# Graph attention on one core: one block of value products a group, the fourth output behind the next queries, the input rounded on ScalarE

**Profiler page.** One profiled execution on the slowest core, in us unless ns is written; L12 is line 12 of the kernel. 1 busy time (PEld: TensorE's weight loads), 2 busy tenths in 40 slices (PEclk: granted clock), 3 DMA queues, 4 the chain that ended last, 5 costly groups with the idle time before them and its releaser, 6 DMA issues.

```text
span 615.6 us, 19088 instructions
## 1 busy us (share of the span) xinstructions
PE 604.9 (98%) x5882; PEld 533.1 (87%) x5882; DVE 556.2 (90%) x2559; ACT 474.3 (77%) x1878; POOL 373.1 (61%) x393
## 2 busy tenths in 40 slices
PE   8989999999999999999999999999999999999995
PEld 7868989898898988989889898988989889898895
DVE  5887998999899999999999989998999999999997
ACT  3988786887778878787787868877688777877891
POOL 3675664746657476583756747466574665837752
PEclk9999999999999999999999999999999999999999
DMA  8220031311303131031310313113031310313102
GB/s 273 95 70 2 13 118 45 119 51 58 113 0 119 51 112 58 0 119 51 119 51 5 118 46 119 51 52 118 0 119 51 109 62 0 119 51 104 53 2 103
DMA packets 30695, 44.99 MB, mean 73 GB/s; under 512 B 1232, under 2 KB 28368, under 8 KB 30672
## 3 DMA queue, kind: packets, MB, share of 16 engines
q1 hardware_dynamic: 30672, 44.70, 21.1%
HBM read 32.11 MB, written 12.58 MB: 73 GB/s over the span
## 4 chain that ended last, share of the span: by engine, by line
PE 92%; DVE 4%; ACT 2%; DMA 1%; issue 1%; SPq 0%; POOLq 0%; POOL 0%; DVEq 0%
PE ps_proj L777 30%; PE ps_proj L797 17%; PE ps_proj L787 16%; PE ps_scores L822 13%; PE ps_scores L813 8%; PE ps_oT L834 8%; DVE neg_logits L473 2%; ACT probs L343 1%; DMA wk_raw<-in_wkT 1%; DVE abs_max L481 0%; DVE row_scale L494 0%; DVE v L523 0%; SPq L189 0%; DVE probs_T L536 0%; ACT q_sb L353 0%
## 5 line engine op out<-in xcount | busy, mean ns | idle before, releaser
L343 ACT ACTIVATE probs<-neg_logits,neg_max 128x128 f32<-128x128 f32 x768 | 300.2, 404 | 96.2 <-DVE neg_max L473 96.2
L270 POOL TENSOR_TENSOR probs<-probs,row_scale 128x512 f32<-128x512 f32 x192 | 203.7, 1065 | 217.8 <-DVE row_scale L494 217.5
L473 DVE CUSTOM_DVE_ANT_0 neg_logits<-ps_scores,neg_adj 128x128 f32<-128x128 f32 x768 | 165.8, 285 | 1.5 <-PE ps_scores L813 1.2
L343 ACT ACTIVATION_READ_ACCUMULATOR probs<-neg_logits,neg_max 128x1 f32 x768 | 154.0, 201 | 0.0
L481 DVE TENSOR_REDUCE abs_max<-neg_logits 128x4 f32<-128x512 f32 x192 | 126.1, 676 | 0.0
L359 ACT COPY probs_T<-ps_scores 128x512 f32<-128x512 f32 x189 | 96.9, 602 | 16.4 <-PE ps_scores L822 16.3
L822 PE MATMUL ps_scores<-ident,probs 128*128 128x128 f32 x768 | 91.8, 273 | 1.8 <-DVE neg_max L473 1.8
L822 PEld LDWEIGHTS ps_scores<-ident,probs 128*128 128x128 f32 x768 | 86.4, 141 | 5.9 <-DVE neg_max L473 2.7
L797 PE MATMUL ps_proj<-wo_hi,oT_hi 128*128 128x384 f32 x189 | 65.9, 349 | 0.0
L797 PE MATMUL ps_proj<-wo_hi,oT_lo 128*128 128x384 f32 x189 | 64.0, 338 | 0.0
L797 PE MATMUL ps_proj<-wo_lo,oT_hi 128*128 128x384 f32 x189 | 64.0, 338 | 0.0
(11 more groups left out here) (84 smaller groups left out, 1051.3 us busy)
## 6 DMA issues: line engine op xcount, KB each, us to landing
xT_raw<-in_xT SPq DMA_DIRECT2D x15, 768.0 KB, 5.6
x_rows<-in_x SPq DMA_DIRECT2D x15, 768.0 KB, 4.6
out<-y SPq DMA_DIRECT2D x15, 768.0 KB, 3.6
adj_raw<-in_adj SPq DMA_DIRECT2D x16, 256.0 KB, 3.6
xT_raw<-in_xT SPq DMA_DIRECT2D x3, 256.0 KB, 3.5
x_last<-in_x SPq DMA_DIRECT2D x1, 768.0 KB, 6.0
out<-y_last SPq DMA_DIRECT2D x4, 192.0 KB, 2.0
wv_raw<-in_wvT SPq DMA_DIRECT2D x1, 576.0 KB, 8.0
```

Source lines behind the costliest of these rows:

```text
L270: nc.gpsimd.tensor_tensor(e, e, row_scale[:, u % E_RING].unsqueeze(2).to_broadcast([P, HC, N]), ALU.mult).then_inc(probs_scaled, 1)
L343: last = nc.scalar.activation(probs[:, r, h], neg_logits[:, u % A_RING, h], ACT.Exp, scale=-1.0, bias=neg_max[:, r, h:h + 1], accum_out=ex ...
L473: last = nc.vector.tensor_tensor_reduce(out=neg_logits[:, u % A_RING, h], in0=ps_scores[h][:, b * N:(b + 1) * N], in1=neg_adj[:, b], scale ...
```

**Starting point.**

| | us |
|---|---|
| median of 3 runs (617.01 to 617.89) | 617.13 |
| the profiled execution, its own time | 617.69 |
| span of its trace | 615.6 |
| TensorE matmuls busy | 604.9 (98%) |
| VectorE busy | 556.2 (90%) |
| ScalarE busy | 474.3 (77%) |
| GpSimd busy | 373.1 (61%) |

**Reference program.**

```python
q = (x @ Wq.T).reshape(B, N, 12, 32)
k = (x @ Wk.T).reshape(B, N, 12, 32)
v = (x @ Wv.T + bv).reshape(B, N, 12, 32)
a = einsum('bnhd,bmhd->bhnm', q, k) * 384 ** -0.5 + adj[:, None]
a = where(all(a == 0, axis=-1)[..., None], -inf, a)
a = nan_to_num(softmax(a, axis=-1))
o = einsum('bhnm,bmhd->bnhd', a, v).reshape(B, N, 384)
y = x + o @ Wo.T + bo
out = (y - mean(y)) / sqrt(var(y) + 1e-5)
```

**Change tried.** The transposed probabilities get a ring of 12 buffers instead of 4. In the loop the three blocks of value products of a group, which stood at the start of three different steps, become one block at the start of the second step of the following group; their three results go to `ps_oT` and to two of the projection banks, and the assignment of those banks changes. The first key product of the next group moves ahead of the transposes of the third step, and the fourth output projection moves from the third step's first half to its end, behind the next group's first queries. Its residual, its statistics and the group's layer norm move to the first step of the group after. The rounding of the input (`round_xT`) goes from VectorE to ScalarE in every group, behind the second step's last exponentials. GpSimd adds the output bias in the second step instead of the first.

```diff
-    A_RING, E_RING, PT_RING = 4, 12, 4
+    A_RING, E_RING, PT_RING = 4, 12, 12
...
-        V_BANK = (1, 2, 0, 1)
-        OUT_BANK = (2, 0, 1, 2)
+        V_BANK = (0, 2, 1, 2)
+        OUT_BANK = (0, 1, 2, 2)
...
+        def oT_bank(g, c):
+            return ps_oT if c == 0 or known(g, 0) or known(g, GROUPS - 1) else ps_proj[3 - c]
...  (GpSimd, body)
-                    if prev and cur and s == 0:
+                    if prev and cur and s == 1:
                         for b in range(GB):
                             add_bo(g - 1, b)
...
-                    if nxt and cur and s == 2:
-                        for kc in range(NC):
-                            low_xT(g + 1, kc)
                     for j in range(GB):
                         if cur:
                             scale(g, GB * s + j)
+                        if prev2 and cur and s == 0 and j == 0:
+                            inverse_deviation(g - 2)
+                        if cur and nxt and s == 1 and j == 3:
+                            for kc in range(NC):
+                                low_xT(g + 1, kc)
...  (ScalarE)
-                if u % GB == 0 and not (known(g, 0) and u == 0):
-                    act.wait_ge(values_done, at(g, STEPS, u // GB - 1))
+                if u % GB == 0 and not known(g, 0):
+                    act.wait_ge(values_done, at(g - 1, STEPS, u // GB))
...
+            def round_xT(g, kc):
                 if kc == 0:
+                    act.wait_ge(xT_loaded, g * 16)
+                    act.wait_ge(v_product, at(g - 1, GB, GB - 1))
                 nc.scalar.copy(xT_hi[:, kc], xT_raw[:, kc]).then_inc(xT_hi_done, 1)
...  (ScalarE, body)
-                    w = chunk_of(g, s - 2, prev, cur)
-                    if w and s < 2 and (prev2 or s):
-                        round_oT(*w, first=False)
+                    elif prev2 and s == 1:
+                        for c in range(NC):
+                            round_oT(g - 1, c, first=False)
...
+                        if s == 2 and nxt:
+                            exp_unit(g, GB * s + 2, prev)
+                            copy_qk(g + 1, 0)
...
+                        if s == 1 and nxt:
+                            for kc in range(NC):
+                                round_xT(g + 1, kc)
...  (VectorE, body; the residual of output 3, the statistics and the norm go to s == 0)
-                    if w and s < 2 and (prev2 or s):
-                        low_oT(*w)
+                    elif prev2 and s == 1:
+                        for c in range(NC):
+                            low_oT(g - 1, c)
...
-                    if nxt and cur and s == 1:
-                        for kc in range(NC):
-                            round_xT(g + 1, kc)
...  (TensorE)
-            def first_half(g, s, outs=(1, 2, 3)):
+            def first_half(g, s, nxt, outs=(1, 2)):
...
                         project_out(g - 1, b, ps_proj[OUT_BANK[b]])
+                    if nxt:
+                        pe.wait_ge(y_done, at(g - 1, GB, 0))
+                        project_qk(g + 1, 0)
...
                 if s == 2 and nxt:
-                    for i in range(2):
-                        pe.wait_ge(y_done, at(g - 1, GB, 1 + i))
-                        project_qk(g + 1, i)
+                    pe.wait_ge(y_done, at(g - 1, GB, 1))
+                    project_qk(g + 1, 1)
+                    pe.wait_ge(y_done, at(g - 1, GB, 2))
+                    project_out(g - 1, 3, ps_proj[OUT_BANK[3]])
...  (TensorE, body)
-                    if w := chunk_of(g, s - 2, prev, cur):
-                        values(*w, very_first=False)
+                    if known(g, 1) and s < 2:
+                        values(0, s + 1, very_first=False)
+                    elif prev2 and s == 1:
+                        for c in range(STEPS):
+                            values(g - 1, c, very_first=False)
                     scores(g, s, prev)
```

More of the change, by code:

```diff
@@ L114, in graph_attention @@
         bo_added = sem("bo_added")
+        bo_last_added = sem("bo_last_added")
         qk_product = sem("qk_product")
@@ L210, in body @@
                     sp.dma_start(x_last[:], x[g * GB:(g + 1) * GB].rearrange("b n d -> n b d")).then_inc(x_last_loaded, 16)
+                if prev2 and cur:
+                    sp.wait_ge(y_done, at(g - 2, GB, GB - 1))
+                    load_x(g - 1)
                 if prev2:
                     store(g - 2)
[L213 to L216, removed]
                 if prev and not cur:
@@ L223, in first_group @@
                 body(0, prev2=False, prev=False, cur=True, nxt=True)
+                load_x(0)
             bodies(sp, first_group, body)
@@ L264, in add_bo_last @@
                     pool.wait_ge(x_last_loaded, 16)
-                nc.gpsimd.tensor_tensor(x_last[:, b], x_last[:, b], bo_rows[:], ALU.add).then_inc(bo_added, 1)
+                nc.gpsimd.tensor_tensor(x_last[:, b], x_last[:, b], bo_rows[:], ALU.add).then_inc(bo_last_added, 1)
             def scale(g, u):
@@ L282, in next_adj, with inverse_deviation @@
                     negate_adj(g, b)
+            def inverse_deviation(g):
+                pool.wait_ge(var_eps_done, at(g, 1, 0))
+                nc.gpsimd.tensor_tensor(inv_std[:], var_eps[:], neg_half[:], ALU.pow).then_inc(inv_std_done, 1)
             def first_group():
@@ L299, in body @@
                 for s in range(STEPS):
-                    if prev and cur and s == 0:
+                    if prev and cur and s == 1:
                         for b in range(GB):
                             add_bo(g - 1, b)
-                    if cur and not nxt and s == 1:
+                    if cur and not nxt and s == 0:
                         for b in range(GB):
                             add_bo_last(b)
-                    if nxt and cur and s == 2:
-                        for kc in range(NC):
-                            low_xT(g + 1, kc)
                     for j in range(GB):
@@ L311, in body @@
                             scale(g, GB * s + j)
+                        if prev2 and cur and s == 0 and j == 0:
[3 more added lines that the diff above has]
+                                low_xT(g + 1, kc)
                         if nxt and cur and s == 2 and j == 1:
                             next_adj(g + 1)
-                        if prev and cur and s == 2 and j == 3:
-                            pool.wait_ge(var_eps_done, at(g - 1, 1, 0))
-                            nc.gpsimd.tensor_tensor(inv_std[:], var_eps[:], neg_half[:], ALU.pow).then_inc(inv_std_done, 1)
+                        if cur and not nxt and s == 2 and j == 3:
+                            inverse_deviation(g - 1)
                 if prev and not cur:
@@ L365, in round_oT @@
                     act.wait_ge(out_product, at(g - 1, GB, GB - 1))
-                nc.scalar.copy(oT_hi[:, oT_slot(g, c)], ps_oT[:]).then_inc(oT_hi_done, 1)
-            def first_round_xT(kc):
+                nc.scalar.copy(oT_hi[:, oT_slot(g, c)], oT_bank(g, c)[:]).then_inc(oT_hi_done, 1)
+            def round_xT(g, kc):
                 if kc == 0:
-                    act.wait_ge(xT_loaded, 16)
-                    act.wait_ge(v_product, GB)
+                    act.wait_ge(xT_loaded, g * 16)
+                    act.wait_ge(v_product, at(g - 1, GB, GB - 1))
                 nc.scalar.copy(xT_hi[:, kc], xT_raw[:, kc]).then_inc(xT_hi_done, 1)
@@ L398, in first_group @@
                 for kc in range(NC):
-                    first_round_xT(kc)
+                    round_xT(1, kc)
                 round_oT(0, 0, first=True)
@@ L412, in body @@
                 for s in range(STEPS):
-                    w = chunk_of(g, s - 2, prev, cur)
-                    if w and s < 2 and (prev2 or s):
-                        round_oT(*w, first=False)
+                    if known(g, 1) and s == 1:
+                        round_oT(0, 2, first=False)
+                    elif not cur and s < 2:
+                        round_oT(g - 1, s + 1, first=False)
+                    elif prev2 and s == 1:
+                        for c in range(NC):
+                            round_oT(g - 1, c, first=False)
                     if cur:
@@ L422, in body @@
                             copy_qk(g, 3)
-                    if w and s == 2:
-                        round_oT(*w, first=False)
+                        if s == 2 and nxt:
+                            exp_unit(g, GB * s + 2, prev)
+                            copy_qk(g + 1, 0)
+                        if s == 2 and not nxt:
+                            round_oT(g, 0, first=False)
                     if t := chunk_of(g, s - 1, prev, cur):
@@ L428, in body @@
                     if cur:
-                        exp_unit(g, GB * s + 2, prev)
+                        if s < 2 or not nxt:
+                            exp_unit(g, GB * s + 2, prev)
                         if s == 0:
                             copy_qk(g, 4)
-                        if s == 2 and nxt:
```

(134 more changed lines are left out.)

**Outcome.** New time over old: 1.0041, so close to no change.

The changed kernel took 620.25 us (median of 6 runs, 619.54 to 620.73); the kernel before took 617.59 us beside it (6 runs, 617.01 to 617.89). The ratio is 1.0041, 95% interval 1.003 to 1.0053: slower by 0.4%, 2.7 us. The profiled span went from 615.6 to 618.1 us.

What follows compares the result with a forecast made beforehand. The prediction took TensorE alone to bound the steady groups: 5.0 us saved on switches, eaten by 4.2 to 5.6 us of waits over 14 groups, gave no change, 617.0 us, range 612.5 to 621.0.

Steps and rivals of the forecast that it cites:

- TensorE's own sequence sets the pace: Steady groups: TensorE is busy for all 37.40 us of a 37.40 us period; VectorE, ScalarE and GpSimd have time to spare.
- two switches between kinds of matmul: Value-product blocks: two a group lose a switch of 0.18 us each, 0.36 us, over 14 groups 5.0 us saved.
- a pitch of 26 ns: Value products: 31 starts take 0.80 us, 26 ns each, so 32 take 0.83 us of a block's 1.01.
- a wait of 0.3 to 0.4 us a group for the low parts: Next group's first key product, third pass: ready at 333.7, low parts at 334.0; 4.2 to 5.6 us lost over 14 groups.
- the forecast chain: ScalarE's last exponential ends at 328.70; about 0.5 us later GpSimd scales (0.99 us), then makes three low parts (3.81 us): 334.0.
- The rounding fits into ScalarE's idle time: Input rounding moved to ScalarE: claimed to fit into that engine's idle time; no cost was put on it.
- the forecast's strongest way to be faster: Third pass: low parts come just before it, no wait arises, 5.0 us go, to 612.1 us; faster had chance 0.35.

**Why the prediction was wrong.**

The forecast was no change, 617.0 us, as the balance of 5.0 us saved and 4.2 to 5.6 us lost; the kernel became slower by 2.7 us, 620.25 us. The main cause is a wait inside the loop that the forecast had seen and sized too small. TensorE reaches the third pass of the next group's first key product (a pass is one of three partial products) before GpSimd has made the low parts of the input that it multiplies. A group loses 0.49 us, more than the 0.36 us that the new order saves TensorE. With this wait taken away (GpSimd makes the low parts one unit earlier), and with the second one that stands right behind it (ScalarE copies the next queries before its last exponentials), the same kernel took 613.66 us, 3.9 us under the kernel before. TensorE's period, the time for a group of four graphs, was then 37.04 us, against 37.53 us in the changed kernel and 37.40 us before. The rest of the loss was paid once, 0.3 to 0.7 us in the first group and 0.4 us in the last; the forecast had put nothing there.

**TensorE's own sequence sets the pace, the others have time to spare.** Right for the kernel before, where TensorE is busy for 37.40 of 37.40 us, and again for the one with both waits taken away, 37.03 of 37.03 us. In the changed kernel it is busy for 37.35 of 37.55 us.

**What is saved: 0.36 us a group from two switches between kinds of matmul.** The total was right, its parts were not. Without waits the period is 37.04 us against 37.40, 0.36 us less. The value products gave 0.27 of it (2.76 us for 96 in one block, against 3.03 in three), since each further 32 in the block cost 0.87 us (2.76 less 1.01, halved) and not the 0.83 that a pitch of 26 ns gives. Most of the rest, 0.08 us, came from the next queries' last pass: it took 0.78 us in front of value products and takes 0.70 us in front of the fourth output. The Trainium skill, in "TensorEngine Tiling (Array Packing)", Key Properties, says that a change of tiling mode drains TensorE. By that rule a block saves where it removes changes between the value products (32 output columns each), the scores (32 rows each) and the full-size products, and the trace agrees: 1.01 us for 32 value products in front of the scores, 0.90 us for 32 that more value products follow.

**What is lost: a wait of 0.3 to 0.4 us a group for the low parts.** This is the term that was mis-sized. Place and cause were right: the forecast chain was last exponential, row scale, scaling of that unit, 3.8 us of low parts. So were the instants. Counted from where the third step's scores start, the forecast had TensorE at the third pass after 5.8 us and the low parts after 6.1; measured are 5.7 and 6.0, and TensorE did start the third pass 0.35 us late. But the cost of a wait is more than the wait. The pass behind it also needs 0.79 us until the next product starts, not 0.70, so the key product takes 2.54 us instead of 2.10, 0.44 us more in the group read here and 0.46 in the mean of 14. All in all the period is 0.49 us longer than the 37.04 us without the two waits. Less the 0.36 us saved this leaves 37.53 - 37.40 = 0.13 us a group, 1.8 us in 14; the forecast had put saving and loss equal.

**The rounding fits into ScalarE's idle time.** True: right behind the rounding ScalarE still sits idle for 0.64 us, and the move did help. With the rounding back on VectorE the kernel took 630.18 us, since the low parts came still later and the wait grew from 0.35 to 1.04 us.

**Without the first wait the kernel would take 612.1 us.** This was the forecast's strongest way to be faster, and it missed a second limit. With the wait for the low parts alone taken away the kernel took 618.78 us, only 1.5 us less, because the next scores then waited 0.4 us for ScalarE's copy of the queries, which stands behind the step's last exponentials. With that copy alone made earlier it took 620.4 us, no gain at all.

**Left out of the sum: the written-out groups.** The new assignment of banks lets the first group's first value projection wait 1.42 us for a copy that it did not need before. A part of it is won back before the loop: the second group's value projections start 0.3 us later than before in the trace of the changed kernel, and up to 0.7 us later in the traces of other runs with the new banks. With the first group's old banks the kernel took 619.25 us, 1.0 us less. In the last group the fourth output now shares the third's bank and starts 1.47 us after the value products began, where it was 1.01. The end comes 0.4 us later, read from the trace and not tried alone. Loop 1.8, first group 0.3 to 0.7 and end 0.4 make 2.5 to 2.9 us, against 2.7 us measured (1.9 to 3.3 us by the interval).

**What to carry to other kernels.**

When the engine that sets the pace has its instructions moved forward, work out when each operand will be ready, from the order in its producer's queue as it will be. Add to the wait what the restart costs: here a wait of 0.35 us cost 0.44.

Positions in the producers' queues can decide the sign. The new order was worth 0.6% once two things were changed: GpSimd made the three low parts before one scaling and not after it, and ScalarE made a copy before the last exponentials and not after them. Neither change gave the gain alone, so after taking away one wait look for the next behind it.

After changing a loop's bank assignment, look at the first and last groups too, whose waits differ.

**What was not expected of the hardware.**

- The idle time in TensorE's lines understates a pause. The wait before the third pass is listed with 0.19 us, while starts that are 0.70 us apart elsewhere were 1.05 us apart. The Trainium skill, in "Perfetto Trace Analysis", Tensor Engine Instruction, says that the end of a matmul in the profile is an estimate from its size. No run here shows the true end. What the trace shows is that passes overlap in the list: the pass before the wait is listed up to 297.48 (296.62 and 0.86), though without the wait its successor would have started at 297.32, so 0.16 us of the pause count as busy. Compare starts, not idle times.
- How soon TensorE goes on after a producer's listed end differed: 0.06 us after GpSimd's last low part (297.61 to 297.67), but 0.28 us after ScalarE's copy of the queries (303.19 to 303.47, in the run with the low parts made earlier). The records of TensorE's sequencer show a difference: the third pass has one wait, on its first weight load, while three waits stand one behind the other in front of the scores. The first of them, for the copy, was passed at 303.2 and the second only at 303.4. That these further steps make up the gap is likely, but no run changed their number.
